# Four slots instead of two for the transposed gathered rows, with TensorE and ScalarE three tiles ahead of the projection

### What is the reference?

```python
def _L1_gnn_ref(x, edge_index, weight, attn_l, attn_r):
    xt = jnp.matmul(x, weight).reshape(-1, heads, out_ch)       # 4 heads of 64
    row, col = (edge_index[0], edge_index[1])
    alpha_l = jnp.einsum('ehd,hd->eh', xt[row], attn_l)
    alpha_r = jnp.einsum('ehd,hd->eh', xt[col], attn_r)
    alpha = jax.nn.softmax(jax.nn.leaky_relu(alpha_l + alpha_r, 0.01), axis=1)
    tmp = jnp.einsum('nh,nhd->nd', alpha[:n], xt[col[:n]])
    out = jnp.broadcast_to(tmp[:, None, :], (n, heads, out_ch))
    return out.reshape(n, heads * out_ch)

x = _layernorm(x + _L0_gnn_ref(x, L0_gnn_U, L0_gnn_Dmat, L0_gnn_head_w, edge_index), axis=-1)
x = _layernorm(x + _L1_gnn_ref(x, edge_index, L1_gnn_weight, L1_gnn_attn_l, L1_gnn_attn_r), axis=-1)
```

### Which lines change?

`gT` and its PSUM banks get four slots (banks 0, 1, 6 and 7). `gT` moves from the space of `dspace` to that of `acc`, which the second layer doesn't use otherwise. TensorE transposes tile n before it projects tile n - 3, and ScalarE copies the transposed tile n + 3 before it copies the projection of tile n; before, both distances were one. ScalarE finishes the previous group at the last tile of a group, where before it did so at the sixth, or at the last of a smaller group.

```diff
+GB = 4
@@ program
+        gT = acc[:, :, :].rearrange("p t c -> p (t c)")[:, 0:GB * 512].rearrange("p (r d) -> p r d", r=GB)
-        gT = dspace[:, :, :, :].rearrange("p h t d -> p h (t d)")
+        gT_bank = [psum[0], psum[1], psum[6], psum[7]]
@@ transpose_rows, TensorE
-                if n >= 2:
-                    pe.wait_ge(gT_ready, n - 1)
+                if n >= GB:
+                    pe.wait_ge(gT_ready, n - GB + 1)
...
-                        last = T.transpose(psum[n % 2][:, (a * DC + c) * P:(a * DC + c + 1) * P], ...
+                        last = T.transpose(gT_bank[n % GB][:, (a * DC + c) * P:(a * DC + c + 1) * P], ...
@@ project_rows, TensorE: gT[:, n % 2, ...] becomes gT[:, n % GB, ...]
-            for n in range(NT + 1):
+            for n in range(NT + GB - 1):
                 if n < NT:
                     transpose_rows(n)
-                if n >= 1:
-                    project_rows(n - 1)
+                if n >= GB - 1:
+                    project_rows(n - GB + 1)
@@ copy_rows_T, ScalarE
-                if n >= 2:
-                    act.wait_ge(xt1_ps, n - 1)
-                A.activation(gT[:, n % 2, :], psum[n % 2][:, :], ACT.Copy).then_inc(gT_ready, 1)
+                if n >= GB:
+                    act.wait_ge(xt1_ps, n - GB + 1)
+                A.activation(gT[:, n % GB, :], gT_bank[n % GB][:, :], ACT.Copy).then_inc(gT_ready, 1)
@@ ScalarE's loop
-            copy_rows_T(0)
+            for n in range(GB - 1):
+                copy_rows_T(n)
             for g, (n0, n1) in enumerate(L1_GROUPS):
                 for n in range(n0, n1):
-                    if n + 1 < NT:
-                        copy_rows_T(n + 1)
+                    if n + GB - 1 < NT:
+                        copy_rows_T(n + GB - 1)
                     copy_xt(n, g, n0)
                     if g >= 1 and n == n0:
                         exp_logits(g - 1, *L1_GROUPS[g - 1])
-                    if g >= 1 and n == min(n0 + 5, n1 - 1):
+                    if g >= 1 and n == n1 - 1:
                         finish_group(g - 1, *L1_GROUPS[g - 1])
```

More of the change, by code:

```diff
@@ L1318, in transpose_rows @@
                 pe.wait_ge(rows_in[h][t], 32 * (n // (2 * T7) + 1))
-                if n >= 2:
-                    pe.wait_ge(gT_ready, n - 1)
+                if n >= GB:
+                    pe.wait_ge(gT_ready, n - GB + 1)
                 for a, rows_of_tile in enumerate((xin, xTb)):
                     for c in range(DC):
-                        last = T.transpose(psum[n % 2][:, (a * DC + c) * P:(a * DC + c + 1) * P], rows_of_tile[:, h, t, c * P:(c + 1) * P], ident[:, :])
+                        last = T.transpose(gT_bank[n % GB][:, (a * DC + c) * P:(a * DC + c + 1) * P], rows_of_tile[:, h, t, c * P:(c + 1) * P], ident[:, :])
                 last.then_inc(gT_ps, 1)
@@ L1333, in project_rows @@
                 for c in range(DC):
-                    T.matmul(to[:, 0:XW], gT[:, n % 2, (DC + c) * P:(DC + c + 1) * P], wx[:, c, 0:XW], start=(c == 0), stop=False)
+                    T.matmul(to[:, 0:XW], gT[:, n % GB, (DC + c) * P:(DC + c + 1) * P], wx[:, c, 0:XW], start=(c == 0), stop=False)
                 for c in range(DC):
-                    last = T.matmul(to[:, HO:XW], gT[:, n % 2, c * P:(c + 1) * P], wx[:, c, XW:WW], start=False, stop=(c == DC - 1))
+                    last = T.matmul(to[:, HO:XW], gT[:, n % GB, c * P:(c + 1) * P], wx[:, c, XW:WW], start=False, stop=(c == DC - 1))
                 last.then_inc(xt1_ps, 1)
-            for n in range(NT + 1):
+            for n in range(NT + GB - 1):
                 if n < NT:
                     transpose_rows(n)
-                if n >= 1:
-                    project_rows(n - 1)
+                if n >= GB - 1:
+                    project_rows(n - GB + 1)
         @block.scalar
```

### What does the profiler show before the change?

The page is one execution under the profiler, slowest core; times in us unless marked ns, Lnnn a source line. Parts: engine busy times, 40 slices in busy tenths (PEclk is TensorE's granted clock), DMA queues, the critical chain, the costliest instruction groups (busy, mean ns, idle before and its releaser), DMA issues.

```text
span 2787.7 us, 56512 instructions
## 1 busy us (share of the span) xinstructions
PE 1922.5 (69%) x15172; PEld 1467.0 (53%) x15173; DVE 1932.2 (69%) x5868; ACT 1575.7 (57%) x3634; POOL 1894.9 (68%) x1939
## 2 busy tenths in 40 slices
PE   7766676676776767767767667667666655967764
PEld 4444555554555555555555555555555543646654
DVE  5657677677668668668767767767866856936655
ACT  4524556656556655655555655655665654646555
POOL 3277777777777777777777777777777753057760
PEclk9955655555555565555555655555556556988886
DMA  7411111111111111111111111111111136744441
GB/s 213 119 26 44 36 42 42 34 42 42 34 42 42 34 42 42 34 42 42 36 41 42 41 35 42 42 34 42 42 34 42 38 86 221 220 132 144 144 131 52
DMA packets 184030, 183.92 MB, mean 66 GB/s; under 512 B 47738, under 2 KB 150656, under 8 KB 183968
## 3 DMA queue, kind: packets, MB, share of 16 engines
q0 software_dynamic: 63488, 82.04, 13.9%
q1 hardware_dynamic: 120480, 101.12, 11.7%
HBM read 138.76 MB, written 44.26 MB: 66 GB/s over the span
## 4 chain that ended last, share of the span: by engine, by line
POOL 40%; DVE 26%; issue 17%; PE 9%; ACT 4%; DMA 3%; POOLq 0%; DVEq 0%; SPq 0%; ACTq 0%
POOL arena L504 39%; DVE xTb L793 5%; DVE arena L751 5%; DMA arena<-z_table,sidx 2%; DVE arena L882 2%; PE bank L1306 2%; ACT arena L1529 2%; PE bank L1052 2%; DVE agn L992 2%; DVE arena L872 2%; PE bank L1310 1%; DVE stats L1002 1%; DVE xto L989 1%; DVE arena L997 1%; PE bank L1334 1%
## 5 line engine op out<-in xcount | busy, mean ns | idle before, releaser
L504 POOL DMA_INDIRECT arena<-z_table,sidx x1664 | 1649.2, 991 | 556.2 <-issue 507.0
L1179 PE MATMUL bank<-arena 128*128 x4992 | 558.9, 220 | 91.7 <-DVE xin L759 50.7
L1179 PEld LDWEIGHTS bank<-arena 128*128 128x128 bf16 x4992 | 444.6, 104 | 215.5 <-issue 113.9
L1447 ACT ACTIVATE arena<-bank 128x272 f32<-128x272 f32 x416 | 272.1, 657 | 449.7 <-PE bank L1194 445.1
L759 DVE TENSOR_TENSOR xin<-arena,bank 128x512 f32<-128x512 f32 x208 | 142.5, 685 | 552.4 <-DMA arena<-z_table,sidx 536.2
L1194 PE MATMUL bank<-xto,arena 128*128 128x68 bf16 x4992 | 317.0, 246 | 183.4 <-DVE xto L882 177.3
L1194 PEld LDWEIGHTS bank<-xto,arena 128*128 128x128 bf16 x4992 | 285.6, 132 | 207.2 <-issue 108.7
L1420 ACT ACTIVATE acc<-xTb 128x68 f32 x1632 | 368.0, 309 | 16.1 <-DVE xTb L793 5.6
L1491 ACT ACTIVATE xto<-arena 128x544 bf16<-128x544 f32 x416 | 260.6, 655 | 132.6 <-DVE arena L872 120.0
L1167 PE MATMUL bank<-ident_b,arena 128*128 128x128 bf16 x1664 | 209.9, 305 | 136.1 <-DVE arena L751 135.9
L751 DVE TENSOR_SCALAR arena<-iota_b,didx 128x128 bf16<-128x128 bf16 x1664 | 293.6, 269 | 6.5
(11 more groups left out here) (228 smaller groups left out, 2851.4 us busy)
## 6 DMA issues: line engine op xcount, KB each, us to landing
arena<-z_table,sidx POOLq DMA_INDIRECT x1664, 2.4
xmz_table<-agn SPq DMA_DIRECT2D x49, 256.0 KB
x_table<-arena SPq DMA_DIRECT2D x14, 896.0 KB, 4.5
dspace<-in_x SPq DMA_DIRECT2D x48, 256.0 KB
xin<-in_x SPq DMA_DIRECT2D x13, 896.0 KB, 5.4
arena<-in_x SPq DMA_DIRECT2D x13, 896.0 KB, 11.0
out<-arena SPq DMA_DIRECT2D x13, 896.0 KB, 4.4
xto<-xmz_table SPq DMA_DIRECT2D x6, 896.0 KB, 7.2
```

What stands on the lines that cost most here:

```text
L504: pool.indirect_dma_start(zs[:, h, j, 0:KR], None, z_table, bass.IndirectOffsetOnAxis(ap=sidx[:, h, j:j + 1], axis=0)).then_inc(gathered[h ...
L1179: last = T.matmul(zd_ps[g % 2][:, u * KR:(u + 1) * KR], onehotT[:, g * G + u, :], z3[:, bass.ds(tiles[u], 1), s, :].rearrange("p a c -> p ...
L1447: A.activation(sums[:, :, 1 + q * Q:1 + (q + 1) * Q].rearrange("p c j -> p j c"), sum_ps[q % 2][:, 0:Q * AW].rearrange("p (j c) -> p j c", ...
```

### How fast was the old version?

| | us |
|---|---|
| median of 3 runs | 2805.35 |
| lowest and highest run | 2788.53, 2805.88 |
| profiled execution, its own time | 2789.51 |
| its span | 2787.7 |
| busy PE (TensorE matmuls) | 1922.5 |
| busy DVE (VectorE) | 1932.2 |
| busy ACT (ScalarE) | 1575.7 |
| busy POOL (GpSimd) | 1894.9 |
| first gather of the second layer starts at | 2459.06 |
| last gather of the second layer starts at | 2713.8 |

### What was expected?

The prediction took the second layer's ring between ScalarE and VectorE to set the pace; 33.9 us saved in eleven steps less 5.0 for the late start gave 28.9 us saved, forecast 2775 us, range 2752 to 2789.

### What happened to the run time?

The kernel now needs 1.5% less time.

| | before | changed |
|---|---|---|
| median of 4 executions each, us | 2805.61 | 2755.98 |
| lowest and highest, us | 2788.53, 2809.12 | 2752.04, 2758.47 |
| profiled execution, its own time | 2789.51 | 2753.79 |
| its span | 2787.7 | 2752.0 |
| first gather of the second layer to the end of the span | 328.6 | 299.9 |

Ratio 0.985, 95% interval 0.981 to 0.989. In a later job the changed kernel had a median of 2772.2 us (9 executions) beside 2796.6 us (12) of the kernel before: ratio 0.989, interval 0.985 to 0.993. The kernel is faster by 1.1 to 1.5%.

What follows compares the result with a forecast made beforehand.

Steps and rivals of the forecast that it cites:

- A ring between ScalarE and VectorE: Second layer, between table loads for the exponentials: predicted to set the pace, 21.55 us for seven tiles before the change.
- a late start: Second layer's first group: asking for tile n+3 early completes it two tiles later, at 2.51 us a tile, costing 5.0 us.
- the new ring: Second layer's groups of seven: predicted 18.5 us, 3.08 us less per group, 33.9 us over eleven steps.
- the last small step of the kernel before: Small groups at the end, 2744.76 to 2763.23 us: finished at their last tile, no TensorE piece between, 18.47 us.
- the gathers (17.6 us for seven tiles): GpSimd in the second layer: 17.6 us for seven tiles, just below the new ring, binding only in the first two groups.
- three tiles ahead: Second layer: the next group's first projection (2.07 us for four wide matmuls) is done while ScalarE waits for the variance.
- the level: Whole kernel's time: earlier runs lay between 2788.5 and 2805.9 us, blurring the level by more than half the saving.
- The way to not faster: Second layer: TensorE idles behind full slots, ScalarE copies late, saving vanishes, 2810 us; chances 0.45 within 1%, 0.06 slower.

### Why was the prediction right, and what it missed?

**Main cause of the outcome.** A ring between ScalarE and VectorE sets the pace of the second layer: exponentials, weighted sum and variance, square roots and norms (the finish), and the next group's exponentials. The change shortens it from 21.59 to 18.60 us for seven tiles (mean of eleven), since the projection of the next group's first tile (2.07 us for its four wide matmuls and 0.66 for the narrow ones) is no longer waited for behind the norms. One moved line does that: with ScalarE's finish of the previous group put after the last tile's copies and nothing else changed, 28.4 us are gained. With the whole change the eleven rings give 32.9 us, a late start takes 4.9 us back (the first group waits for the rows of two more tiles), smaller steps add 0.7, and 28.7 us are gained in the stretch from the first gather of the second layer to the end.

**Terms that held.** The prediction read the new ring from the last small step of the kernel before, where the finish already stood at the group's last tile and no TensorE piece was in the chain: 18.47 us, 3.08 us less than a ring, 33.9 us for eleven. Measured were 32.9. It charged two tiles of gathers, 5.0 us, for asking three tiles ahead while rows arrive just in time; measured 4.9, and with three slots instead of four 2.5 us. It expected the gathers (17.6 us for seven tiles) to bind in the first two groups only. That held in the changed kernel's first trace: ScalarE did not wait for the variance of the first two groups, and did for each later one. The step between the first two loads took 21.4 us, the next 19.07, and the later ones 18.4 to 18.8. TensorE still waited 23.5 us for gathered rows in the eleven rings (1.0 before), which stayed hidden behind that wait. Sum predicted 28.9, measured 28.7 in the first pair of traces (25.4 between the two later ones, 327.8 against 302.4). That the first pair comes within 0.2 us is partly chance: the rings gave 1.0 us less than forecast, and small steps that were not forecast gave 0.7.

**The step that missed: what makes the projection leave the ring.** The prediction said that with three tiles ahead it is done while ScalarE waits for the variance, as if depth were needed. Depth is enough to take it out of the ring, but it is not needed, and alone it does not reach the ring that was forecast. With only one line changed, so that ScalarE normalizes the previous group after its copies of the current group's last tile and no longer after the sixth, and with two slots as before, the stretch took 300.2 us against 328.6 before and 299.9 with the whole change. The step of 18.47 us that it argued from came from the kernel with two slots, at a finish on a group's last tile, and so already pointed to the place of the finish. With the four slots alone the stretch took 306.8 us and the ring 19.38, since two copies and VectorE's wait for its last tile stay behind the norms. Each part alone removes the same wait, so their gains of 28.4 and 21.8 us do not add. Beside the moved finish, the slots give 3.6 us in the rings (18.93 to 18.60 each, since ScalarE's copies are then done before the square roots), 1.1 us between the first two loads and 0.6 us in the small groups, and cost 4.9 us at the start: 0.3 us in all, which is less than two traces of one kernel differ by (2.5 us), so no net gain of the slots is shown.

**The term that was mis-sized: the level.** The prediction subtracted 28.9 us from the median of three executions, 2805 us, which gives 2776, and said 2775; the first median was 2756.0, 19 us lower and only 4 us inside the lower end of the range. That it fell inside is in part luck of the draw. Of the 35.7 us between the two traced spans, 7.0 lie ahead of the first gather, where TensorE's clock rose earlier in the changed kernel's execution (0.94 granted on average between 2340 and 2360 us, against 0.55), in a stage that the change does not touch. More executions put the kernel before at 2788.8 us (31) and 2796.6 us (12, another chip than those), and the changed one at 2772.2 us (9) beside the latter, 24.4 us apart. The lowest executions of all jobs, 2779.6 and 2752.0 us, lie 27.6 us apart, close to the gain of the second layer. So some 20 us of the 49.6 between the first medians are best read as scatter between executions. Of these only the 7.0 us were seen in the pair of traces; for the rest the cause stays open.

**The way to not faster.** The prediction's strongest rival was that TensorE would idle behind full slots as long as before and ScalarE's copies end late. In the eleven rings TensorE's wait for ScalarE's copies fell from 72.1 to 21.0 us. The matmuls do stay slow at the start of a group (2.07 us for four, at a granted clock of 0.50, now overlapped), but ScalarE still had 24.1 us of slack over eleven groups before the square roots. With two slots and the finish moved, that slack was 3.0 us and the ring 0.33 us longer: the mechanism exists and is small.

### What carries over to other kernels?

Where one engine interleaves two streams, look first at the order of its instructions: moving one call by one tile gave 28.4 us, and two more slots in two memories gave 0.3 us on top, no more than the scatter of single traces. Search the chain of waits for a step that already has the new form, as the small last group here: its 18.47 us forecast the new ring within 0.2 us. And a stage that starts just as its rows arrive pays for every tile of depth with the time of one tile, so take the smallest depth that empties the ring. Here the start alone speaks against the fourth slot (29.1 us to the first load with three, 31.4 with four) and the ring does not speak for it (18.58 and 18.60 us), only the small groups do, by 0.5 us; the sums (297.7 and 299.9 us, and 300.2 with two slots and the moved finish) are too close for one trace each to rank them.

### What did the runs show of the hardware?

TensorE's granted clock stayed at half (1.2 GHz) for tens of microseconds in some executions although the engine was busy. In the execution with the slots alone it was 0.50 in each of three slices from 2340 to 2400 us in which TensorE was busy for all 60 us, and 0.78 in the next; in the changed kernel's first trace it was at 0.94 in the first of these slices, in the same stage, which the slots do not touch. The stage's end moved by 30 us with it (2452 to 2482 us for the first gather). Executions of one kernel spread over 32 to 35 us, 2779.6 to 2814.5 for the kernel before; that the clock makes up all of this spread was not shown. Looked at in short pieces the rate is half or full: with the slots alone it read 0.50 up to 2408 us and 1.00 from 2409 us on, so the 0.78 is the average of both over a slice; the Trainium skill, page "TensorE: Matmul & The Clock Gate", section "What's actually happening", says the same of the gate.

A switch of ScalarE's function table takes 1.28 us. Each ring has two, but only the one for the exponentials is in the chain shown; the one for the square roots is done while ScalarE waits for the variance. The Trainium skill, page "ScalarE: Activation LUTs", section "What ACT_TABLE_LOAD costs", has about 1283 ns for the load, which the trace bears out, and adds about 1380 ns for a drain, which it does not. In the kernel before, the copy ahead of a load ends at 2593.48 us (2593.09 and 0.39), the load starts at 2593.50 and the exponentials at 2594.79, so no more than the 1.28 us is lost. These are the rows of its timeline of ScalarE:

```profile
2593.09 0.39 ACT L1554 ACTIVATE xto<-bank 128x260 f32<-128x260 f32 x1 [2.15 <-PE bank L1336]
...
2593.50 1.28 ACT L1559 ACT_TABLE_LOAD   x1
...
2594.79 0.23 ACT L1559 ACTIVATE lg<-lg 128x28 f32<-128x28 f32 x1
```
